# Where the value products of an attention step are issued: two quads at the odd position instead of one at each position

**Trace summary.** How to read it: one execution, slowest core, us unless ns; L and a number is a source line. 1 busy time by engine, 2 the same in 40 slices (tenths; PEclk the granted TensorE clock), 3 DMA queues, 4 the chain that set the end, 5 groups by cost and what they waited for, 6 DMA issues and landing times.

```text
span 1048.4 us, 16917 instructions
## 1 busy us (share of the span) xinstructions
PE 952.7 (91%) x5508; PEld 643.9 (61%) x5508; DVE 666.7 (64%) x1882; ACT 734.6 (70%) x1133; POOL 402.5 (38%) x347
## 2 busy tenths in 40 slices
PE   5899999999999999987889999999999999998950
PEld 3234545455454545443588887888888888887850
DVE  4225286564838554464786788666677667678847
ACT  3799788777878777776656675666676666677836
POOL 4101020513222140305136357745554555455436
PEclk9899999999999999999899999999999999999985
DMA  8574716437181784915123355866665455668749
GB/s 285 142 246 82 261 52 215 131 95 267 48 277 50 239 306 112 337 76 194 59 94 101 85 143 133 216 167 171 154 164 146 126 133 126 133 180 229 205 70 281
DMA packets 58207, 171.15 MB, mean 163 GB/s; under 512 B 10512, under 2 KB 27408, under 8 KB 52240
## 3 DMA queue, kind: packets, MB, share of 16 engines
q1 hardware_dynamic: 39210, 138.01, 39.8%
q0 software_dynamic: 18768, 31.76, 16.2%
q10 hardware_dynamic: 150, 0.41, 0.2%
HBM read 98.57 MB, written 71.57 MB: 162 GB/s over the span
## 4 chain that ended last, share of the span: by engine, by line
PE 65%; DVE 15%; ACT 7%; issue 5%; DMA 4%; POOL 3%; SPq 0%; ACTq 0%; DVEq 0%; POOLq 0%
PE PH L1785 14%; PE PO L996 7%; PE PS L1013 7%; PE PB L1079 7%; PE PY L1816 5%; PE PB L1816 4%; ACT E L615 3%; PE PY L1821 3%; PE PA L1044 2%; PE PY L1817 2%; PE PA L1066 2%; PE PB L1817 2%; DVE HP L1726 2%; PE PT L1796 1%; PE PB L1113 1%
## 5 line engine op out<-in xcount | busy, mean ns | idle before, releaser
L615 ACT ACTIVATE E<-PS,VV 128x1024 f32<-128x1024 f32 x256 | 271.2, 1116 | 44.5 <-PE PS L1013 43.4
L1785 PE MATMUL PH<-XP,W1P 128*128 128x512 f32 (+1 forms) x1104 | 229.1, 364 | 12.8 <-DVE HP L1726 7.7
L1785 PEld LDWEIGHTS PH<-XP,W1P 128*128 128x128 f32 x1104 | 181.7, 188 | 54.1 <-DVE HP L1726 12.0
L1553 POOL DMA_INDIRECT choice_rows<-Y,DI x78 | 130.4, 1672 | 115.9 <-DVE Y L1686 93.0
L1013 PE MATMUL PS<-OPB,OPA 102*128 102x512 bf16 x512 | 139.8, 387 | 13.0 <-ACT E L615 7.1
L1726 DVE TENSOR_TENSOR HP<-PH,HP 128x512 fp32r<-128x512 f32 x156 | 106.7, 686 | 60.2 <-ACT HP L1632 59.8
L1627 ACT ACTIVATE PH<-PH,B 128x512 f32<-128x512 f32 (+1 forms) x184 | 107.5, 596 | 48.3 <-PE PH L1785 39.1
L996 PE MATMUL PO<-E,VA 128*32 128x512 f32 x1024 | 137.5, 609 | 0.0
L1013 PEld LDWEIGHTS PS<-OPB,OPA 102*128 102x128 bf16 x512 | 36.6, 98 | 158.2 <-ACT E L615 82.8
L1618 ACT CAST W2P<-WG 128x512 fp32r<-128x512 f32 x92 | 56.7, 621 | 98.2 <-PE PB L1817 64.0
L478 POOL DMA_INDIRECT expert_rows<-PAY,SLOT x64 | 63.0, 984 | 148.1 <-issue 76.8
(11 more groups left out here) (251 smaller groups left out, 1522.4 us busy)
## 6 DMA issues: line engine op xcount, KB each, us to landing
expert_rows<-ZERO SPq DMA_DIRECT2D x8, 4160.0 KB
WG<-experts SPq DMA_DIRECT2D x23, 1152.0 KB, 5.8
WG<-experts SPq DMA_DIRECT2D x23, 1028.0 KB, 5.2
OPB<-q_parts SPq DMA_DIRECT2D x192, 64.0 KB
q_parts<-QP SPq DMA_DIRECT2D x48, 128.0 KB
OPA<-q_parts SPq DMA_DIRECT2D x31, 192.0 KB
choice_rows<-ZERO SPq DMA_DIRECT2D x1, 5120.0 KB, 14.6
X<-x SPq DMA_DIRECT2D x8, 512.0 KB, 8.1
```

Of the source, the lines that this page charges most:

```text
L615: a.activation(E[:, s % 2, h, :, :], PS[:, u % 2, :, :], ACT.Exp, scale=vec("tau_t")[:, 4 * (s // 2) + h:4 * (s // 2) + h + 1]).then_inc(e ...
L1553: g.indirect_dma_start(out=ys, out_offset=IND(ap=DI[:, t % 3, i:i + 1], axis=0), in_=Y[:, t % 2, i, :], in_offset=None, compute_op=ALU.add ...
L1785: last = m.matmul(PH[:, u % BANKS, at:at + w], W1P[:, a, k * HID + c * P:k * HID + c * P + P], XP[:, o, k, 0:w], start=(k == 0 and (a, o) ...
```

**Timings so far.**

| what | before |
|---|---|
| median of 3 runs | 1052.12 us |
| profiled execution, its own time | 1050.32 us |
| its span | 1048.4 us |
| TensorE busy | 952.7 us (91%) |
| ScalarE busy | 734.6 us (70%) |
| VectorE busy | 666.7 us (64%) |
| mean granted TensorE clock | 0.975 |
| scores, value products: TensorE busy | 139.8 us, 137.5 us |
| exponentials: ScalarE busy, mean of one | 271.2 us, 1116 ns |
| value products, first and last start | 39.2 us, 500.6 us |

**Reference program.**

```python
def _token_diffusion(x, Wqk, Wv, Wo, tau):
    b, n, d = x.shape
    dh = d // H
    qk = (x @ Wqk).reshape(b, n, H, dh).transpose(0, 2, 1, 3)
    v = (x @ Wv).reshape(b, n, H, dh).transpose(0, 2, 1, 3)
    dot = jnp.einsum('bhnd,bhmd->bhnm', qk, qk)
    q2 = jnp.sum(qk * qk, axis=-1)
    logits = (2.0 * dot - q2[..., :, None] - q2[..., None, :]) / math.sqrt(dh)
    logits = logits * tau
    attn = jax.nn.softmax(logits, axis=-1)
    out = jnp.einsum('bhnm,bhmd->bhnd', attn, v)
    out = out.transpose(0, 2, 1, 3).reshape(b, n, d)
    return out @ Wo
...
x = x + _token_diffusion(_layernorm(x, ln1_w, ln1_b), ...) * gamma1
x = x + _channel_diffusion(_layernorm(x, ln2_w, ln2_b), ...) * gamma2
```

**Modification.** At an even position `att_end` of TensorE now issues nothing. At an odd position it issues both quads of the step before, `jc` 0 and then 1, after the scores and the other work of that position. The matmuls, their operands, the waits inside `pv` and the other engines' programs are as they were. The two quads of a batch's last step that the next batch issues move in the same way; `drain0` and `drain1` after the last body stay.

```diff
             def att_end(b, par, pos, first):
-                if pos > 1:
-                    pv(b, par, pos // 2 - 1, pos % 2)
-                elif not first:
-                    pv(b - 1, 1 - par, SETS - 1, pos % 2)
+                if pos % 2 == 0:
+                    return
+                for jc in range(2):
+                    if pos > 1:
+                        pv(b, par, pos // 2 - 1, jc)
+                    elif not first:
+                        pv(b - 1, 1 - par, SETS - 1, jc)
             do["att_end"] = att_end
```

**Effect.** Change in run time: +2.3%.

The changed kernel takes 1075.66 us (median of 4 runs, 1073.71 to 1079.04) against 1052.6 us for the kernel before (4 runs, 1051.53 to 1053.34): the ratio is 1.0227 with a 95% interval of 1.0204 to 1.0249, 23.1 us slower. The profiled execution took 1074.65 us, its span is 1072.8 us, 24.4 us over that of before.

What follows compares the result with a forecast made beforehand. The prediction took TensorE to bound the kernel in the attention bodies. 29 holes cost 25 to 29 us, pairs save 0 to 6 us, sum plus 22 us: 1073 us, range 1060 to 1084 us.

Steps and rivals of the forecast that it cites:

- TensorE bounds the bodies and holes are what counts: Attention bodies: TensorE busy 48.68 of 50 us, ScalarE 39.48 us, so what counts is holes left by moved quads.
- at position 4 the next scores start no sooner without the quad: Position 4: next scores wait for the same PSUM buffer release without the quad; about 1.0 us lost.
- the nearly empty positions 6 and 12 lose as much: Positions 4, 6 and 12 of the five full bodies, empty or nearly so: 15 losses of 0.85 to 1.0 us.
- the rival: Later slack of TensorE in each body absorbs the waits, pairs save 0.1 us each: 1046 us; chance 0.07 for faster.
- a position with about 2 us of other work loses nothing: Even positions with other work, such as the 1.98 us projection: it covers the exponentials and nothing is lost.
- three holes of 0.85 to 1.0 us: Each full body: positions 4, 6 and 12 lose 0.85 to 1.0 us each.
- the first, second and last bodies lose 14 holes of 0.85 to 1.0 us: Bodies that leave stages out: some 14 empty even positions in all, 0.85 to 1.0 us lost at each.
- back-to-back pairs save up to 0.1 us each: Odd positions: two quads in a row save filling and draining, 0 to 6 us over 64 pairs.
- The sum itself: Whole kernel: losses of 25 to 29 us against savings of 0 to 6 us, given as plus 22 us.

**Why the prediction was right, and where its steps were off.**

The forecast was 1073 us (1060 to 1084), slower; measured were 1075.66 us. In the words used here, a body is one batch in 16 positions, a step is an even position and the odd one behind it, a quad is four matmuls of value products, and a hole is time in which TensorE waits. The kernel before issues one quad at the end of each position, the changed one two, a pair, at the end of each odd one. Five of the eight bodies are full: all other stages of the work run in them as well.

The main cause of the outcome is the one forecast: a quad of value products at an even position ran inside the time of a chain through ScalarE (scores, two exponentials, release of the buffer that the next scores need) and cost nothing there. Behind the odd position's work it costs its 0.86 us, and the chain is as long as before. The number that shows it: 24 idle quads (their weights are zero, so they add nothing) put into the even positions 4, 8 and 12 of the changed kernel, three in each body, made TensorE busy 2.65 us more in a body and left the body at 62.67 us against 62.68 us. And with single quads put back for real in the four steps at positions 4 to 9 and 12/13 the kernel took 1050.76 us, 1.0002 of the kernel before (0.9983 to 1.0022), although the other half of the steps kept their pairs. There a gain of 0.78 us at 12/13 in each full body made up for what the pairs kept in the other steps cost.

- That TensorE bounds the bodies and holes are what counts: right. In a full body it is idle 4.34 us against 1.50 us, +2.84 us, and busy 0.85 us less.
- That at position 4 the next scores start no sooner without the quad, 0.85 to 1.0 us lost: right. The stretch is 2.81 us against 2.82 us, and the step grew from 7.81 to 8.66 us. The quad of 1.06 us does not cover most of the two exponentials (2.12 us), as the forecast says of it, but half of them; nothing hangs on it, as scores and a wait of 0.25 us fill the rest.
- That the nearly empty positions 6 and 12 lose as much: wrong in size. They lost 0.21 and 0.07 us in a full body, because TensorE had waited there before for VectorE (0.45 us for the copy `NF`, 0.52 us for `OH`), and those waits went. So the rival, that slack absorbs the holes (1046 us), held at these two positions and not for the whole. At 12/13 the chain itself became shorter, 6.66 us in place of 7.48 us, as VectorE gets the `dist` matmuls of position 11 before the quads. With the quad of position 10 back in its old place the same pair cost 0.86 us.
- That a position with about 2 us of other work loses nothing: wrong. Step 8/9 lost 0.85 us though 1.5 us of other TensorE work stands at position 8, since the chain there is not two exponentials but two exponentials and ScalarE's write of `OTN`, which the projection of position 9 reads: 4.20 us in both kernels. Step 2/3 lost 0.23 us, as the query projection of position 3 then waited 0.50 us for ScalarE's copy `QP` out of its bank.
- So in a full body 0.85 + 0.21 + 0.85 + 0.07 us, +0.23 us at 2/3 and -0.23 us at 14/15, about 1.99 us, stood against a forecast of three holes of 0.85 to 1.0 us less what the pairs save. That the sum came out near is in part luck: the term for 6 and 12 was too large by about 1.6 us, that for 8 was missing, and the saving of the pairs came only at one step.
- That the first, second and last bodies lose 14 holes of 0.85 to 1.0 us, some 12 to 14 us: near, 10.8 us up to the last body's position 14. Three empty steps of the first body grew by 0.86 us each (4.41 to 5.27 us). But 1.67 us of the last body's 3.20 us is not a hole; there the output projection took 5.39 us at a granted clock of 0.72 and 3.72 us at 1.00 in the kernel with the idle quads.
- That back-to-back pairs save up to 0.1 us each: two quads take 1.86 us where two apart take 2.00 us, but only step 14/15 is shorter for it (0.23 us); at 0/1 and 10/11 another wait takes it up. Before the experiments I counted 0.14 us times 64 as a gain. With half of the exponentials left out in both kernels the change cost 13.1 us (1040.77 and 1053.85 us), where I had expected a gain of 3 us. So ScalarE's time sets a part of the loss: halving the exponentials cut it from 23.1 to 13.1 us. This supports the cause less sharply than the idle quads do, as the copies and short waits of the other engines stayed.
- The sum itself: 25 to 29 us less 0 to 6 us has its middle at 24 us and not at 22, and 1052 us and 22 us are 1074 us. The error is small beside those above.

The TensorEngine Tiling (Array Packing) page of the Trainium skill, section Key Properties, says that changing the tiling mode drains TensorE. The trace agrees in direction: four scores followed by value products (128x32 tiles) take 0.97 us to the next start, followed by full-width float32 work 0.87 us. Two quads in a row have one such change fewer than two apart; whether that is their 0.14 us no run shows.

What is left: in the profiled execution 3.8 us of the 24.4 us lie in the experts' last part, where one load of weights stood 7.80 us in the chain that ended last and the clock was 0.50 from 970 to 975 us. The same part took 150.7 us before, 154.5 us after, 154.3 us with the idle quads, but 151.3 us with the change kept only at positions 4 to 9 and 12/13, so it does not follow the loss in the bodies. Whether the full change brings it was not settled.

**What to carry to other kernels.**

Before work is moved to where it seems to fit better, mark the chains that go through another engine (scores, exponentials, what that engine does next, release) and see which of your engine's instructions stand inside them. Here those inside were free, as the chain was longer than they are, and outside each cost 0.86 of its 1.00 us. Look for the consumer at the end of the chain, not for how full a position looks: position 8 had 1.5 us of other work and still lost 0.85 us. A chain can also be shortened by moving work behind what the other engine waits for, as at position 10.

**What the runs showed of the hardware that was not expected.**

Waits of well under 1 us each, close together, were followed by a lower clock in some bodies and not in others. With the change kept only at positions 4 to 9 and 12/13 three waits of 0.78, 0.40 and 0.53 us stood ahead of a pair of value products that took 3.39 us, near the 1.2 GHz level (granted clock 0.55), in place of 1.92 us at 2.4 GHz; the mean of the step was 0.79. In the same kernel the third body, with the same waits, kept 1.00. Such stretches came in the fourth, fifth and sixth bodies. Of the Trainium skill, the page TensorE: Matmul & The Clock Gate, section A second HAM failure mode: psum-queue depth-cycling, tells of a kernel whose clock swings as TensorE idles briefly between groups of matmuls that cycle through PSUM. The three bodies whose clock fell agree, and the third body, with the same waits, does not. The kernel with the change kept only in the other steps (0 to 3, 10/11, 14/15) had such a stretch as well, in its last body (granted 0.50 from 455 to 457 us), so it is not bound to the pairs that cost most. So a hole can cost more than its length, and TensorE work that computes nothing may pay: 18.9 us over the kernel before with 24 idle quads, 23.1 us over without. Of the difference the trace shows 1.67 us as clock in one projection; the rest is not accounted for, and the intervals of the two just overlap.
